# Picking stage in the sign stages' banks, and exponential before rounding, in the drain of a pipelined top-k attention kernel

### What is the reference?

```python
scores = jnp.einsum('bhqd,bhkd->bhqk', qn, kn) / temp[:, None, None, :]
vals, idx = jax.lax.top_k(scores, kk)            # kk = S // 4 = 64
w = jax.nn.softmax(vals, axis=-1)
attn = zeros.at[rows, idx].set(w)
out = jnp.einsum('bhqk,bhkd->bhqd', attn, v)
out = out.transpose(0, 2, 1, 3).reshape(B, S, D) @ Wo + bo
gate = jax.nn.sigmoid(x @ Wg + bg)
attention = gate * out + (1.0 - gate) * x        # x here is the layer norm's output xn
result = x_in + attention + jnp.einsum('bsi,oi->bso', xn, jnp.sign(weight))
```

### Which lines change?

In laps with i >= 34 (B + 2), stage c3 uses slot 0, which the sign stages had and which only the threshold transposes still use there; f stays in slot 1. In the same laps ScalarE's list in step g holds the exponential of step g first and the rounding of step g-1 after it. In all other laps the order and the slots are as before. In lap 36 there is no exponential, so its rounding stands alone.

```diff
--- before.py
+++ after.py
@@ -102,6 +102,10 @@
     return out
 
 
+def slot_of(name, i):
+    return 0 if name == "c3" and static(i) and i >= B + 2 else SLOT[name]
+
+
 class Count:
 
 
@@ -257,7 +261,7 @@
         turns = lambda i: sum(1 for g in TURN if sets_on(i, g))
 
         def njobs(k):
-            return lambda i: sum(1 for g in range(STEPS) for j in jobs(i, g) if SLOT[j] == k)
+            return lambda i: sum(1 for g in range(STEPS) for j in jobs(i, g) if slot_of(j, i) == k)
 
         def csig(name, per, unit=1, credit=0):
             return Count(sem(name), per, unit, credit)
@@ -360,15 +364,15 @@
 
         def slot_index(i, g, job):
 
-            k, n = SLOT[job], 0
+            k, n = slot_of(job, i), 0
             for gg in range(g + 1):
                 for j in jobs(i, gg):
                     if (gg, j) == (g, job):
                         return n
-                    n += SLOT[j] == k
+                    n += slot_of(j, i) == k
 
         def wait_full(eng, i, g, job):
-            wait(eng, full[SLOT[job]], i, slot_index(i, g, job) + 1)
+            wait(eng, full[slot_of(job, i)], i, slot_index(i, g, job) + 1)
 
         def readers(name, i, g):
 
@@ -394,7 +398,7 @@
                     for j in jobs(ii, gg):
                         if back_by == 0 and (gg, j) == (g, job):
                             break
-                        if SLOT[j] == SLOT[job]:
+                        if slot_of(j, ii) == slot_of(job, i):
                             before.append((gg, j))
                     else:
                         continue
@@ -615,9 +619,9 @@
                     for hh in range(2):
                         for kt in range(T):
                             h = 2 * g + hh
-                            mm = pe.matmul(slot[SLOT[st]][:, hh * 512 + kt * S:hh * 512 + (kt + 1) * S],
+                            mm = pe.matmul(slot[slot_of(st, i)][:, hh * 512 + kt * S:hh * 512 + (kt + 1) * S],
                                            operand(k_stack, st, h, kt * P, P), operand(q_stack, st, h, 0, S), start=True, stop=True)
-                    mm.then_inc(full[SLOT[st]].sem, 1)
+                    mm.then_inc(full[slot_of(st, i)].sem, 1)
 
                 def count(mask, col, j, g):
 
@@ -865,6 +869,23 @@
                     act.copy(cnt[g // 4][:, lo:hi, :, :].rearrange("p c t h -> p (c t h)"),
                              p_cnt[:, lo * T * HH:hi * T * HH]).then_inc(s_cnt.sem, 1)
 
+                def high(g):
+
+                    if on("f", i if g else prev(i)):
+                        gp = (g - 1) % STEPS
+                        wait(act, s_probs, i, g)
+                        act.copy(p_hi[gp % 2][:, :, :, :].rearrange("p a t s -> p (a t s)"),
+                                 weights[gp % 2][:, :, :, :].rearrange("p a t s -> p (a t s)")).then_inc(s_phi.sem, 1)
+
+                def exponential(g):
+
+                    if on("f", i):
+                        wait(act, s_plo, i, g - 1 + on("f", prev(i)))
+                        wait_full(act, i, g, "f")
+                        act.activation(weights[g % 2][:, :, :, :].rearrange("p a t s -> p (a t s)"), slot[SLOT["f"]][:, :], ACT.Exp,
+                                       scale=scale_now[:, 0:1]).then_inc(s_exp.sem, 1)
+
+                late = static(i) and i >= B + 2
                 if on("f", i):
                     wait(act, s_exp, i, 0)
                     act.copy(scale_now[:, :], escale_r[:, bass.ds(i - 4, 1)]).then_inc(s_scale.sem, 1)
@@ -872,11 +893,8 @@
                 px = slot[SLOT["x"]]
                 for g in range(STEPS):
                     copy_values(g)
-                    if on("f", i if g else prev(i)):
-                        gp = (g - 1) % STEPS
-                        wait(act, s_probs, i, g)
-                        act.copy(p_hi[gp % 2][:, :, :, :].rearrange("p a t s -> p (a t s)"),
-                                 weights[gp % 2][:, :, :, :].rearrange("p a t s -> p (a t s)")).then_inc(s_phi.sem, 1)
+                    if not late:
+                        high(g)
                     sign(0, g)
                     if g == 1 and fr:
                         wait(act, s_xn, i, 0)
@@ -905,11 +923,9 @@
                         wait_full(act, i, g, "t")
                         n = SETS * PARTS * HH
                         act.copy(thrT[f][:, :], slot[SLOT["t"]][:, :].bitcast(BF16)[0:n, 0:S]).then_inc(s_thrT.sem, 1)
-                    if on("f", i):
-                        wait(act, s_plo, i, g - 1 + on("f", prev(i)))
-                        wait_full(act, i, g, "f")
-                        act.activation(weights[g % 2][:, :, :, :].rearrange("p a t s -> p (a t s)"), slot[SLOT["f"]][:, :], ACT.Exp,
-                                       scale=scale_now[:, 0:1]).then_inc(s_exp.sem, 1)
+                    exponential(g)
+                    if late:
+                        high(g)
                     if g == 2 and fr:
                         wait(act, s_qkvg, i, 1)
                         wait(act, s_t0, i, 2 * on("front", prev(i)))
@@ -1166,7 +1182,7 @@
                     if on("c3", i):
                         wait(dve, s_sel, i, 2 * (g - 1))
                         wait_full(dve, i, g, "c3")
-                        dve.tensor_scalar(mask_d[g % 2][:, :, :, :].rearrange("p a t s -> p (a t s)"), slot[SLOT["c3"]][:, :], 0.0, None,
+                        dve.tensor_scalar(mask_d[g % 2][:, :, :, :].rearrange("p a t s -> p (a t s)"), slot[slot_of("c3", i)][:, :], 0.0, None,
                                           ALU.is_ge).then_inc(s_dmask.sem, 1)
                     piece(g, 0)
                     if g in (1, 5) and on("f", prev(i) if g == 1 else i):
```

### What does the profiler show before the change?

One profiled execution on the slowest core, in us unless ns is written; L12 is line 12 of the kernel. 1 busy time (PEld: TensorE's weight loads), 2 busy tenths in 40 slices (PEclk: granted clock), 3 DMA queues, 4 the chain that ended last, 5 costly groups with the idle time before them and its releaser, 6 DMA issues. The chain is left out here.

```text
span 2111.8 us, 70963 instructions
## 1 busy us (share of the span) xinstructions
PE 1595.6 (76%) x21931; PEld 1248.0 (59%) x21932; DVE 1678.8 (79%) x3821; ACT 1522.7 (72%) x2190; POOL 1520.0 (72%) x4121
## 2 busy tenths in 40 slices
PE   2367889988888998989999999999988877650111
PEld 1245677776666777767777777777677765530010
DVE  5313799999999999999999999999999988872333
ACT  2356788888888888888888888888888976450000
POOL 5565788888888888888888888888888878720000
PEclk9856999999999999999999999999999998655555
DMA  1211111111111111111111111111111000000000
GB/s 36 77 57 53 55 48 52 51 51 51 51 51 51 51 51 51 51 50 50 50 50 51 50 50 50 50 50 50 50 50 55 29 12 8 7 11 21 20 19 23
DMA packets 86571, 92.11 MB, mean 44 GB/s; under 512 B 7008, under 2 KB 81824, under 8 KB 81824
## 3 DMA queue, kind: packets, MB, share of 16 engines
q1 hardware_dynamic: 85344, 90.02, 12.3%
q10 hardware_dynamic: 1088, 0.52, 0.1%
HBM read 45.95 MB, written 40.63 MB: 41 GB/s over the span
## 5 line engine op out<-in xcount | busy, mean ns | idle before, releaser
L618 PE MATMUL slot<-q_stack,k_stack 128*128 (+1 forms) x5120 | 817.8, 291 | 192.5 <-DVE mask_d L1169 127.8
L833 ACT ACTIVATE mask_a<-slot 128x1024 bf16<-128x1024 f32 x768 | 763.4, 1024 | 111.3 <-PE slot L618 98.8
L618 PEld LDWEIGHTS slot<-q_stack,k_stack 128*128 (+1 forms) x5120 | 485.0, 100 | 419.9 <-issue 179.6
L1127 DVE MAX8 top<-p_sel 128x8 f32<-128x256 f32 x1024 | 387.1, 418 | 46.4 <-issue 42.3
L1169 DVE TENSOR_SCALAR mask_d<-slot 128x1024 bf16<-128x1024 f32 x256 | 310.8, 1214 | 62.5 <-PE slot L618 60.7
L649 PE MATMUL p_sel<-k_stack,q_stack 128*128 (+1 forms) x1024 | 267.6, 285 | 26.4 <-DVE top L1127 21.9
L652 PE MATMUL p_sel<-neg_ident,mask_d 128*128 128x128 bf16 x2048 | 269.2, 227 | 0.0
L629 PE MATMUL p_cnt<-half_bf,mask_a 128*128 128x1 bf16 x6144 | 232.3, 164 | 14.8 <-ACT mask_a L833 14.0
L629 PEld LDWEIGHTS p_cnt<-half_bf,mask_a 128*128 128x128 bf16 x6144 | 216.8, 97 | 27.3 <-ACT mask_a L833 15.7
L652 PEld LDWEIGHTS p_sel<-neg_ident,mask_d 128*128 128x128 bf16 x2048 | 207.0, 101 | 16.9
L669 PE MATMUL slot<-v_parts,p_hi 128*128 (+1 forms) x2048 | 159.3, 178 | 32.2 <-DVE p_lo L1186 16.9
(11 more groups left out here) (243 smaller groups left out, 3254.4 us busy)
## 6 DMA issues: line engine op xcount, KB each, us to landing
k_stack<-parts_scratch SPq DMA_DIRECT2D x32, 576.0 KB
q_stack<-parts_scratch SPq DMA_DIRECT2D x96, 192.0 KB
parts_scratch<-parts SPq DMA_DIRECT2D x64, 192.0 KB, 2.0
value_scratch<-v_parts SPq DMA_DIRECT2D x32, 200.0 KB, 2.2
q_stack<-thrT SPq DMA_DIRECT2D x320, 12.0 KB
x_in<-in_L_attn_x SPq DMA_DIRECT2D x32, 128.0 KB, 2.2
base_scratch<-base_r SPq DMA_DIRECT2D x32, 128.0 KB, 1.9
gate_scratch<-gate_r SPq DMA_DIRECT2D x32, 128.0 KB, 1.7
```

The costliest lines, as they stand in the source:

```text
L618: mm = pe.matmul(slot[SLOT[st]][:, hh * 512 + kt * S:hh * 512 + (kt + 1) * S], operand(k_stack, st, h, kt * P, P), operand(q_stack, st, h, ...
L833: act.activation(mask_a[j][:, :, :, :].rearrange("p a t s -> p (a t s)"), slot[SLOT[C[j]]][:, :], ACT.Sign).then_inc(s_mask[j].sem, 1)
L1127: ins = dve.max(top8[gp // 4][:, qt, hp, :], p_sel[:, qt * S:(qt + 1) * S])
```

### What were the times without the change?

| | us |
|---|---|
| median of 3 runs | 2118.09 (2115.37 to 2123.49) |
| profiled execution, its own time | 2114.05 |
| its span in the trace | 2111.8 |
| busy in the span: VectorE, TensorE, ScalarE, GpSimd | 1678.8, 1595.6, 1522.7, 1520.0 |
| mean of one MAX8 (L1127) | 0.418 |

### What happened to the run time?

The edit cost 1.0% of the run time.

The kernel now takes 2140.61 us (median; 2136.32 to 2140.78) against 2117.1 us for the kernel before, each the median of four executions. The ratio of the comparison is 1.0101, with a 95% interval of 1.0076 to 1.0125. So the kernel is slower: by 23.5 us by the medians, by 21.4 us by the ratio.

A forecast was written before the change was run, and what follows sets the result against it. The last two laps with an f stage were taken to bound the end, as the serial exact pass starts only after them. About 15 us in lap 35 and 8 in lap 34 gave +23 us: 2141 us, range 2130 to 2147.

The forecast's parts named there:

- Lap 35: Lap with f alone: a step's loop grows from 3.56 to 5.75 us; seven steps lose about 15 us, step 7 nothing.
- Lap 34: Picking stage and f: masking ends 7.4 us into a step; six steps lose 0.75 us, two about 2, together 8 us.
- The step that missed: Lap 34: TensorE's clock, low already, counts nothing; under the old order the banks bring a step from 6.67 to about 5.9 us.
- each microsecond of these laps moves the end: Last two laps with an f stage: the serial exact pass starts only after them, so each microsecond there moves the end.
- The other side: Lap 34's rounding off the loop, banks' 0.8 us a step kept, lap 35 unchanged: about 2112 us; faster given 0.03.

### Why was the prediction right, and where it was not?

**Main cause.** The exponential was put ahead of work that was ready, and it was not ready itself. This acts in the two laps that the change touches, lap 34 (picking stage and f) and lap 35 (f alone). The f scores of a step go to the one PSUM slot that VectorE's masking of the exponentials of the step before has just read, so they start only after that masking; the rounding to fp16 needs nothing but that masking. With the exponential first in ScalarE's list, the rounding waits about 2.2 us for scores and exponential, and VectorE, whose list has the remainder of the rounding ahead of the next masking, waits for the rounding. Put in alone, with the banks as before, the order made the kernel 1.0133 times as long (1.0104 to 1.0161), with 18.7 us more in lap 34 and 14.4 us more in lap 35. Put in alone, the picking stage's own banks made it 0.9953 times as long (0.9936 to 0.997), with lap 34 9.6 us shorter. Together the two laps are 20.8 us longer.

**Lap 35.** The prediction had the loop of a step go from 3.56 to 5.75 us, with seven steps losing 15 us in all and the eighth, with VectorE's flag work, nothing. The chain of waits after the change has 5.63 us, in the order that was named, the eighth step takes 7.18 us before and after, and the lap is 14.4 us longer. When the scores were given two slots and issued a step early, with the exponential moved ahead of the copy of the values too, so that it did not wait for the masking just before it, an undisturbed step took 3.48 us with the exponential still ahead of the rounding. So in that run the order did no harm, as its input was there. It also gained almost nothing: masking, rounding and remainder alone make the loop of 3.5 us, and the exponential was beside that loop before the change.

**Lap 34.** The prediction had a step of 7.4 us and 8 us for the lap. A step in which TensorE's granted clock was 0.50 throughout took 7.31 us, and the lap is 6.4 us longer. The two steps that also transpose thresholds lost 1.6 and 2.2 us, near the 2 that were forecast. The other six, forecast to lose 0.75 us each or 4.5 in all, lost 2.7 together: the first, at a clock of 1.00, took 6.2 us and lost nothing; two, in which the matmuls right behind the masking still ran at the full clock, lost 0.2 and 0.3; the other three lost 0.6 to 0.95.

**The step that missed.** The prediction counted nothing for TensorE's clock, "low here already", and with it put the gain of the picking stage's own banks, under the old order, at 0.8 us a step. With the banks alone lap 34 gained 9.6 us, 1.2 a step. The mean of the granted clock over the lap was 0.84 there against 0.55 before; where it was 1.00, a step went down to 4.76 us, in which VectorE is never idle, and a step with a mean clock of 0.71 took 5.52. With the whole change it was 0.67, and the lap's loss stayed below the forecast. The low clock was read as a property of the lap, but it went with the waits of the lap: it is 0.55 in both kernels where the picking stage shares the slot of f, and higher in all three where it has its own banks. How much of the gain is the clock's and how much the shorter chain's was not taken apart.

The Trainium skill, page "TensorE: Matmul & The Clock Gate", section "What's actually happening", says that the clock has two levels, 1.2 and 2.4 GHz; the stretches at 0.50 and 1.00 agree, and a figure such as 0.71 is a mean over a stretch that has both.

**The total.** 2141 us was forecast and 2140.61 measured, but the sum was not that exact. That each microsecond of these laps moves the end holds: from the last bound to the end of the span it is 219.3 us before and 219.4 after. The two laps give 20.8 us of the 23 forecast. The medians lie 23.5 us apart, and the ratio of 1.0101 comes to 21.4 us; what is over lies outside the two laps, in work whose instructions did not change. The first bound of lap 34 lies between 1806.31 and 1812.01 us in the five profiles, with the same instructions ahead of it, and twelve executions of the kernel before take 2112.68 to 2123.75 us. So it is luck that the total agrees more closely than 2 or 3 us.

**The other side.** The way to a faster kernel that was named, the banks' gain kept and the rounding off the loop, is what the kernel with the banks alone does: 2109.08 us. The Trainium skill, page "Perfetto Trace Analysis", section "Optimizing Tensor Performance", advises to let independent groups of matmuls go round different PSUM banks, so that reading one overlaps the matmuls of the next; lap 34 agrees, from 53.03 to 43.43 us when only the banks were changed, a gain that holds the higher clock too.

### What carries over to other kernels?

Before an instruction is moved ahead in an engine's list, look up when its input is ready and what that input waits for: moved ahead of ready work, it hands its own wait to everything behind it, on other engines too. An operation that already runs beside the loop has little to gain by being moved earlier: here 14.4 us of lap 35 were lost by moving it, and even with its scores early a step was 3.48 us against 3.56. Two edits in one change can hide each other, and the lengths of the laps of a run with either edit alone, between two instructions that all kernels have, show it at once.

### What did the runs show of the hardware?

TensorE's granted clock in one and the same lap went with the waits of the kernel, in one profile of each. Over lap 34 its mean was 0.55 before and with the order alone, 0.67 in both kernels that have the new order and the new banks, and 0.84 with the banks alone. Without the new banks TensorE stands idle for about 1.4 us in a step between the picking scores and the f scores, waiting for `mask_d`, and the clock lay at 0.50 for most of the lap; with them the eight matmuls run in one go (1.87 us at 0.50, 1.03 at 1.00), and the clock came back to 1.00 several times in the lap. Which of the waits holds the clock down was not tried.
